# The expert stage: router-weighted rows accumulated in DRAM by one indirect transfer per expert, in place of a combine of gathers

### What is the reference?

```python
E, K, F, CAP = (64, 8, 192, 128)
xf = hidden_states.reshape(T, h)
scores = softmax(xf @ router_w.T)
topk_w, topk_idx = top_k(scores, K)
topk_w = topk_w / (topk_w.sum(axis=-1, keepdims=True) + 1e-20)
slot_expert = topk_idx.reshape(-1)
slot_token = repeat(arange(T), K)
onehot = one_hot(slot_expert, E)
pos = (cumsum(onehot, axis=0) * onehot).sum(-1) - 1
valid = pos < CAP
dest = where(valid, slot_expert * CAP + pos, E * CAP)
buf = zeros((E * CAP + 1, h)).at[dest].set(xf[slot_token])
xb = buf[:E * CAP].reshape(E, CAP, h)
hmid = silu(einsum('ech,ehf->ecf', xb, w_gate)) * einsum('ech,ehf->ecf', xb, w_up)
yb = einsum('ecf,efh->ech', hmid, w_down).reshape(E * CAP, h)
yb = concatenate([yb, zeros((1, h))])
slot_out = yb[dest] * topk_w.reshape(-1)[:, None]
out = zeros((T, h)).at[slot_token].add(slot_out)
...
x = x + _L0_ffn_ref(_layernorm(x), ...)
```

### What was edited?

Two DRAM arrays of 640 rows hold running sums; the first begins as the residual, the second as zeroes, and rows 512 to 639 take what is not wanted. The token matmul also brings each slot's router weight, in three bf16 parts, so it has five columns, and the token number is now one row of that product. `h` is multiplied by the weight, so that an expert's output rows are ready to be added. After each expert, GpSimd issues an indirect transfer that adds its 128 rows in DRAM to the rows of their tokens, to the two sums in turn; each waits until the one two experts before has landed. An empty slot gets an index past the last token: the gather skips it, and the sum takes it into row 512 + slot. The gathers of the combine, and the arithmetic for their addresses, are gone; behind the loop both sums are loaded in four tiles each and added.

```diff
...
-    NONE = E * CAP
+    OUT_OF = 1024
...
-    xn_rows, y_rows = dram["xn_rows"], dram["y_rows"]
+    xn_rows, sums = dram["xn_rows"], [dram["sum0"], dram["sum1"]]
...
+        share = m.sb("share", [P, NT, E])
+        share_e = m.sb("share_e", [P, E, NT, 3], BF16)
+        iota_s, limit = m.sb("iota_s", [P, CAP]), m.sb("limit", [P, 1])
+        tok = [m.sb(f"tok{i}", [P, NT, 5], BF16) for i in range(2)]
...
+        row = [m.sb(f"row{i}", [P, 1], I32) for i in range(DEEP)]
+        found = [m.sb(f"found{i}", [P, 5]) for i in range(2)]
+        place = m.sb("place", [P, 1])
+        w = [m.sb(f"w{i}", [P, 1]) for i in range(DEEP)]
...
-                a = At(s, half, LAST)
-                if a.exists:
-                    wait_own(sp, S["y_copied"], a)
-                    sp.dma_start(y_rows[bass.ds(a.e * CAP, CAP), :], y[a.q][:, :]).then_inc(stored[a.q], 16)
-
-            steps(sp, body, 0, E + LAST)
+                if half is None and s == DEEP - 1:
+                    sp.dma_start(sums[0][0:TOK, :].rearrange("(t p) d -> p t d", p=P), g.x[:, :, :])\
+                      .then_inc(sums_begun, 16)
+                    sp.dma_start(sums[0][TOK:TOK + CAP, :], g.xn[:, 0, :]).then_inc(sums_begun, 16)
+
+            steps(sp, body, 0, E)
             sp.wait_ge(xn_stored, 16)
-            for q in range(DEEP):
-                sp.wait_ge(stored[q], 16 * E // DEEP)
+            sp.wait_ge(sums_begun, 32)
             sp.wait_ge(zero_stored, 16)
+            for i in range(2):
+                sp.wait_ge(added[i], 16 * E // 2)
+            for t in range(NT):
+                sp.dma_start(g.x[:, t, :], sums[0][t * P:(t + 1) * P, :]).then_inc(sums_loaded[t], 16)
+                sp.dma_start(other[:, t, :], sums[1][t * P:(t + 1) * P, :]).then_inc(sums_loaded[t], 16)
...
+            pool.dma_start(sums[1].rearrange("(t p) d -> p t d", p=P),
+                           zero[:, :].unsqueeze(1).broadcast_to((P, NT + 1, D))).then_inc(zero_stored, 16)
...
-                                            bass.IndirectOffsetOnAxis(idx[a.q][:, 0:1], 0))\
+                                            bass.IndirectOffsetOnAxis(idx[a.q][:, 0:1], 0),
+                                            bounds_check=TOK - 1, oob_is_err=False)\
                         .then_inc(gathered[a.q], 16)
-
-            steps(pool, body, 0, E)
-            pool.wait_ge(S["dest_ready"], 1)
-            for q in range(DEEP):
-                pool.wait_ge(stored[q], 16 * E // DEEP)
-            pool.wait_ge(zero_stored, 16)
-            for n in range(NT * K):
-                if n >= NG:
-                    pool.wait_ge(S["y_added"], n - NG + 1)
-                pool.indirect_dma_start(yg[n % NG][:, :], None, y_rows,
-                                        bass.IndirectOffsetOnAxis(dest[:, n // K, n % K:n % K + 1], 0))\
-                    .then_inc(y_gathered[n % NG], 16)
+                a = At(s, half, LAST)
+                if a.exists:
+                    if a.static and a.e == 0:
+                        pool.wait_ge(sums_begun, 32)
+                        pool.wait_ge(zero_stored, 16)
+                    wait_own(pool, S["row_ready"], a)
+                    wait_own(pool, S["y_copied"], a)
+                    wait_added(pool, a, 2)
+                    pool.sem_inc(S["add_begun"], 1)
+                    pool.indirect_dma_start(sums[a.p], bass.IndirectOffsetOnAxis(row[a.q][:, 0:1], 0), y[a.q][:, :], None,
+                                            compute_op=ALU.add).then_inc(added[a.p], 16)
+
+            steps(pool, body, 0, E + LAST)
...
+                    pe.wait_ge(S["onehot_ready"], a.e * 2 + 2)
+                    wait_before(pe, S["found_ready"], a, 1)
                     for t in range(NT):
-                        for part in range(2):
-                            last = mm(IDX[:, 0:1], onehot[a.p][:, t, :], tok[:, part, t:t + 1],
-                                      start=(t == 0 and part == 0), stop=(t == NT - 1 and part == 1))
+                        last = mm(IDX[:, 0:5], onehot[a.p][:, t, :], tok[a.p][:, t, :],
+                                  start=(t == 0), stop=(t == NT - 1))
...
-                    wait_dma(act, stored, a, back=DEEP)
+                    wait_added(act, a, DEEP)
...
-                c.link(V.max_index(chosen_u[:, t, :], top[:, t, :], score[:, t, :]))
...
+            dve.wait_ge(S["mask_ready"], 1)
+            c.link(V.tensor_tensor(share[:, :, :], score[:, :, :], mask[:, :, :], ALU.mult))
+            c.link(V.tensor_tensor(share[:, :, :], share[:, :, :], rtotal[:, :].unsqueeze(2).broadcast_to((P, NT, E)),
                                    ALU.mult))
-            c.link(V.tensor_copy(chosen[:, :, :], chosen_u[:, :, :]))
+            for k in range(3):
+                part = share_e[:, :, :, k].rearrange("p e t -> p t e")
+                c.link(V.tensor_copy(part, share[:, :, :]))
+                if k < 2:
+                    c.link(V.tensor_tensor(share[:, :, :], share[:, :, :], part, ALU.subtract))
...
+                    shares = share_e[:, :, :, :].rearrange("p e t k -> p (e t k)")[:, bass.ds(a.e * (3 * NT), 3 * NT)]
+                    V.tensor_copy(tok[a.p][:, :, 2:5], shares.rearrange("p (t k) -> p t k", k=3))\
+                     .then_inc(S["onehot_ready"], 1)
...
-                    V.tensor_copy(idx[a.q][:, :], IDX[:, 0:1]).then_inc(S["idx_ready"], 1)
+                    wait_both(dve, S["idx_ready"], a, 2)
+                    V.tensor_copy(found[a.p][:, :], IDX[:, 0:5]).then_inc(S["found_ready"], 1)
+                    wait_own(dve, S["found_ready"], a)
+                    V.scalar_tensor_tensor(out=place[:, :], in0=found[a.p][:, 0:1], scalar=found[a.p][:, 1:2],
+                                           in1=limit[:, :], op0=ALU.add, op1=ALU.min).then_inc(S["place_ready"], 1)
+                    wait_before(dve, S["h_ready"], a, DEEP)
+                    V.tensor_reduce(w[a.q][:, :], found[a.p][:, 2:5], AX.X, ALU.add).then_inc(S["idx_ready"], 1)
+                    wait_own(dve, S["place_ready"], a)
+                    wait_before(dve, S["row_ready"], a, DEEP)
+                    V.tensor_scalar(idx[a.q][:, :], place[:, :], float(OUT_OF), None, ALU.add)\
+                     .then_inc(S["idx_ready"], 1)
...
-                    V.tensor_tensor(h[a.p][:, :], th[a.p][:, :], GU[a.p][:, F:2 * F], ALU.mult)\
-                     .then_inc(S["h_ready"], 1)
+                    V.scalar_tensor_tensor(out=h[a.p][:, :], in0=th[a.p][:, :], scalar=w[a.q][:, 0:1],
+                                           in1=GU[a.p][:, F:2 * F], op0=ALU.mult, op1=ALU.mult).then_inc(S["h_ready"], 1)
+                    wait_added(dve, a, DEEP)
+                    V.tensor_copy(row[a.q][:, :], idx[a.q][:, :]).then_inc(S["row_ready"], 1)
...
             steps(dve, body, -1, E + LAST)
-            for n in range(NT * K):
-                t, k = n // K, n % K
-                dve.wait_ge(y_gathered[n % NG], 16 * (n // NG + 1))
-                if k:
-                    dve.wait_ge(S["y_added"], n)
-                V.scalar_tensor_tensor(out=g.x[:, t, :], in0=yg[n % NG][:, :], scalar=wk[:, t, k:k + 1],
-                                       in1=g.x[:, t, :], op0=ALU.mult, op1=ALU.add).then_inc(S["y_added"], 1)
+            for t in range(NT):
+                dve.wait_ge(sums_loaded[t], 32)
+                V.tensor_tensor(g.x[:, t, :], g.x[:, t, :], other[:, t, :], ALU.add)
...
+    for i in range(2):
+        dram[f"sum{i}"] = nc.dram_tensor(f"sum{i}", (TOK + 128, D), F32, kind="Internal").ap()
...
```

More of the change, by code:

```diff
@@ L1399, in expert_stage @@
         nmax, total, rtotal = m.sb("nmax", [P, NT]), m.sb("total", [P, NT]), m.sb("rtotal", [P, NT])
-        top, wk = m.sb("top", [P, NT, K]), m.sb("wk", [P, NT, K])
-        chosen_u, chosen = m.sb("chosen_u", [P, NT, K], U32), m.sb("chosen", [P, NT, K])
+        top = m.sb("top", [P, NT, K])
         mask, rank = m.sb("mask", [P, NT, E]), m.sb("rank", [P, NT, E])
@@ L1416, in expert_stage @@
         y = [m.sb(f"y{i}", [P, D]) for i in range(DEEP)]
-        zero = m.sb("zero", [1, D])
-        NG = 6
-        yg = [m.sb(f"yg{i}", [P, D]) for i in range(NG)]
+        zero = m.sb("zero", [P, D])
+        other = m.sb("other", [P, NT, D])
         IDX = g.bank[0]
@@ L1425, in expert_stage @@
         Y = [g.bank[6 + i] for i in range(2)]
-        rw_loaded, xn_stored, zero_stored = m.sem("rw_loaded"), m.sem("xn_stored"), m.sem("zero_stored")
+        rw_loaded, xn_stored, sums_begun = m.sem("rw_loaded"), m.sem("xn_stored"), m.sem("sums_begun")
+        zero_stored = m.sem("zero_stored")
         w_loaded = [m.sem(f"w_loaded{i}") for i in range(DEEP)]
         gathered = [m.sem(f"gathered{i}") for i in range(DEEP)]
-        stored = [m.sem(f"stored{i}") for i in range(DEEP)]
-        y_gathered = [m.sem(f"y_gathered{i}") for i in range(NG)]
+        added = [m.sem(f"added{i}") for i in range(2)]
+        sums_loaded = [m.sem(f"sums_loaded{i}") for i in range(NT)]
```

(69 more changed lines are left out.)

### What does the profiler show before the change?

One profiled execution on the slowest core, in us unless ns is written; L12 is line 12 of the kernel. 1 busy time (PEld: TensorE's weight loads), 2 busy tenths in 40 slices (PEclk: granted clock), 3 DMA queues, 4 the chain that ended last, 5 costly groups with the idle time before them and its releaser, 6 DMA issues. The chain is left out here.

```text
span 3030.1 us, 35239 instructions
## 1 busy us (share of the span) xinstructions
PE 2628.5 (87%) x12248; PEld 1906.1 (63%) x12252; DVE 1843.9 (61%) x2994; ACT 1266.3 (42%) x1792; POOL 1013.8 (33%) x736
## 2 busy tenths in 40 slices
PE   6979999999978689998069999999999999978946
PEld 4747777777774345554046777777777777754733
DVE  3735665656531333332468888888888888732767
ACT  3522222222210022222035777777777777752522
POOL 0011111110100111111524677666667677760002
PEclk8889998999968799999559999999999999988778
DMA  1020000000000379997440000000000000004000
GB/s 52 0 73 28 29 29 15 28 29 29 14 14 0 118 238 287 286 286 243 132 125 22 31 28 25 30 27 25 25 32 25 32 25 29 9 9 173 0 7 14
DMA packets 88106, 198.86 MB, mean 66 GB/s; under 512 B 11297, under 2 KB 30881, under 8 KB 87457
## 3 DMA queue, kind: packets, MB, share of 16 engines
q1 hardware_dynamic: 80256, 171.85, 18.0%
q0 software_dynamic: 7712, 25.17, 2.4%
HBM read 178.11 MB, written 18.88 MB: 65 GB/s over the span
## 5 line engine op out<-in xcount | busy, mean ns | idle before, releaser
L2508 DVE TENSOR_TENSOR lh_lo<-lh_e,lh_hi 128x1024 fp32r<-128x1024 f32 x256 | 446.3, 1744 | 40.2 <-ACT lh_e L2378 40.2
L2438 POOL TENSOR_TENSOR lh_acc<-lh_acc,lh_e 128x512 f32<-128x512 f32 x240 | 355.8, 1482 | 283.2 <-ACT lh_e L2378 273.3
L2441 POOL TENSOR_TENSOR lh_acc<-lh_acc,lh_e 128x512 f32<-128x512 f32 x240 | 387.0, 1613 | 18.8
L2489 DVE TENSOR_REDUCE lh_nmx<-psum 128x1 f32<-128x512 f32 x512 | 332.2, 678 | 82.0 <-PE psum L2203 82.0
L2375 ACT ACTIVATE lh_hi<-psum 128x1024 fp32r<-128x1024 f32 x256 | 262.3, 1024 | 247.6 <-PE psum L2221 247.5
L2369 ACT COPY psum<-lh_mrow 128x1024 f32<-128x1024 f32 x256 | 261.4, 1022 | 6.7
L2378 ACT ACTIVATE lh_e<-psum 128x1024 f32<-128x1024 f32 x256 | 260.7, 1018 | 3.7 <-POOL lh_acc L2441 3.7
L2232 PE MATMUL psum<-lh_hi,la_kv_hl 128*128 128x512 f32 x512 | 242.2, 473 | 0.5 <-ACT lh_cxT L2384 0.5
L702 PE MATMUL psum<-g_xT,dn_w 128*128 128x512 f32 x384 | 201.5, 654 | 20.8 <-DVE dn_A L1251 14.2
L1583 PE MATMUL psum<-moe_gu,moe_xgT 128*128 128x384 f32 x512 | 186.0, 508 | 31.7 <-issue 19.1
L2219 PE MATMUL psum<-lh_qh,la_kvT_hi 128*128 128x512 f32 x512 | 202.6, 396 | 0.0
(11 more groups left out here) (378 smaller groups left out, 5140.2 us busy)
## 6 DMA issues: line engine op xcount, KB each, us to landing
moe_gu<-in_L_ffn_gate_up SPq DMA_DIRECT2D x64, 768.0 KB, 5.3
moe_wd<-in_L_ffn_w_down SPq DMA_DIRECT2D x64, 384.0 KB, 6.2
dn_w<-in_L_attn_W_heads SPq DMA_DIRECT2D x16, 1024.0 KB, 5.5
y_rows<-moe_y SPq DMA_DIRECT2D x64, 256.0 KB, 6.7
lh_r<-in_L_xattn_Wq SPq DMA_DIRECT2D x16, 512.0 KB, 3.4
lh_r<-in_L_xattn_Wo SPq DMA_DIRECT2D x16, 512.0 KB, 3.3
lh_r<-in_L_xattn_w_kc_q SPq DMA_DIRECT2D x16, 384.0 KB, 3.1
kv_raw<-in_ctx SPq DMA_DIRECT2D x16, 256.0 KB, 2.7
```

The lines of the kernel that those rows point to most:

```text
L2438: nc.gpsimd.tensor_tensor(a, a, e[n % 2][:, 0, :], ALU.add).then_inc(S["summing"], 1)
L2441: nc.gpsimd.tensor_tensor(a, a, e[n % 2][:, 1, :], ALU.add).then_inc(S["summed"], 1)
L2489: V.tensor_reduce(nmx[:, t, c:c + 1], src[:, :], AX.X, ALU.max, negate=True).then_inc(S["max_done"], 1)
L2508: V.tensor_tensor(lo[n % 2][:, :, :], e[n % 2][:, :, :], hi[n % 2][:, :, :].bitcast(F32), ALU.subtract).then_inc(S["lo_ready"], 1)
```

### How long did it take before?

| | before |
|---|---|
| time, median of 3 (lowest to highest) | 3031.66 us (3027.41 to 3035.51) |
| the profiled execution: its own time, and its span | 3031.87 us, 3030.1 us |
| busy share of the span: TensorE, VectorE, ScalarE, GpSimd | 87%, 61%, 42%, 33% |
| weight loads of an expert, median from issue to landing over the kernel | 5.3 us (768 KB), 6.2 us (384 KB) |
| store of an expert's rows, the same | 6.7 us (256 KB) |

### Faster or slower?

The kernel now needs 1.7% less time.

| | before | after |
|---|---|---|
| time, median of 4 (lowest to highest) | 3029.53 us (3022.39 to 3035.51) | 2976.12 us (2974.47 to 2981.97) |
| span of the profiled execution | 3030.1 us | 2973.5 us |

The changed kernel takes 0.9826 of the time (95% interval 0.9804 to 0.9847): it is 53 us faster. The two traces, cut at the same events, say where the 56.7 us between the two profiled executions went.

What follows compares the result with a forecast made beforehand. TensorE was taken to pace the loop at 5.95 us an expert, with the combine behind it overlapped by nothing. Combine -37, loop -6 and head +4 summed to -39 us: 2993 us, range 2977 to 3050.

Steps and rivals of the forecast that it cites:

- The combine: Behind the expert loop: 51.3 us that nothing overlaps shrink to about 14.5 us of transfer, loads and one addition, -37 us.
- The loop: In each expert step: four token matmuls instead of eight, about -0.1 us a step, -6 us in all.
- The head: Before the expert loop: zeroes and copies for the sums compete with first weights, more VectorE work before the ranks, +4 us.
- the open term: Accumulating transfer in each expert step: twice a gather's cost, 1.33 us, queues at 5.6 us a step, still below TensorE.
- The strongest way to the other side: In the loop: accumulation costs four gathers (2.7 us) or lands after over two steps; step 6.9 us, +61 us, 3053 us.

### Why was the prediction partly wrong?

The forecast was 2993 us, 39 us faster, within 2977 to 3050; the kernel takes 2976.1 us and is 53 us faster. The main cause of the gain is what was named: the combine behind the expert loop, 32 gathers with 32 scaled additions that nothing overlapped. From the last output copy to the last addition the trace had 51.3 us before and has 15.3 us after, 36 us less. With the combine alone left out of the kernel before, the way from the last output copy to the next norm fell from 57.4 to 4.0 us and the kernel took 2974.5 us against 3033.0. What the forecast missed is mainly a block of VectorE work early in the loop that the change also removes (12.4 us).

- **The combine, forecast -37 us:** right, -36.05 us. What replaces it was put at 14.5 us and took 15.3. Two of its terms were off, and by luck in opposite directions: from the last copy to the first load, with the accumulating transfer in between, it took 5.8 us instead of 4, and the 2.1 MB of loads took 8.8 instead of 9.5; the last addition took 0.7.
- **The loop, forecast -6 us:** wrong, -18.1 us; this is the step that failed. The forecast priced a step in the middle of the loop, where the token matmuls went from eight to four and the step from 5.94 to 5.84 us, 57 times 0.10 us. It left out the block of 36 small VectorE operations for the combine's addresses, which the change removes and which lay in one step early in the loop. The block delayed a copy that TensorE waited for (7.54 us), and the next step ran at a granted clock of 0.63: 24.3 us for two steps that otherwise take 11.9. With the same operations spread over late steps of the kernel before, the way from the first to the last output copy fell from 383.60 to 371.19 us, so there they cost nothing. The whole time of that run, 0.9976 of before (0.9949 to 1.0004), is too coarse to show it.
- **The end of the stage, not in the forecast:** -4.4 us. Before, GpSimd's drain ended 4.4 us behind VectorE's last addition, and the next norm waited for it; after, it ends 8.7 us ahead of that addition. That the drain was the one waited for is read from its rows: the queues of all engines went on within 0.2 us of its end. Why it ended 8.0 us behind the preparation of its last gather stays open. Behind a single gather put at the very end of the changed kernel it took 3.3 us, and the norm's start moved from 1.68 to 2.00 us behind the last addition; with the combine left out, so without a row of 32 gathers, it took 8.4 us, though the last gather itself landed late there.
- **The head, forecast +4 us:** half of it, +2.1 us to the first gate and up matmul. The weights had time to land. TensorE waited for the first gather, and that came later by VectorE's longer chains: its one-hot matrix began 1.2 us later behind the norm, and the index chain added 0.7 us.
- **The accumulation, the open term:** its time stayed hidden, as forecast, though the estimate was low. The forecast put it at 1.33 us of the queues a step, twice a full gather, and the queues at 5.6 us. Measured: the indirect transfers take 32.2% of 250 us over 42.8 steps, 1.88 us; less half a full gather (0.33 us) that is an estimated 1.55 us for an accumulation, and 5.79 us a step for all. With a plain write in its place the indirect transfers took 1.07 us, so by the same subtraction the write costs 0.74 us, and the addition about doubles it. The Trainium skill ("DMA: Bandwidth & Descriptors", section "SDMA does more than copy") lists an addition, as an elementwise reduction of two streams, among the operations of a DMA engine's inline compute units. A second stream fits the rise from 0.74 to 1.55 us; no run here shows where the addition is done.
- **The strongest way to the other side, a step of 6.9 us set by the transfers:** did not come. It needed 2.7 us of the queues for an accumulation, or a landing later than two steps. The accumulations landed in 9.3 us, inside two steps of 5.84, and with plain writes the loop was not a hundredth of a microsecond shorter. But the margin was small: with empty slots gathered too, 0.31 us more a step (5.3% of 250 us over 42.8), TensorE waited longer for weights than its usual half microsecond in four steps, and the loop took 2.2 us more.

Measured by stretches: -36.05 for the combine, -4.4 for the stage's end, -12.4 for the address block, -5.7 for the shorter steps, +2.1 for the head: -56.4 us between the profiled executions, where the medians differ by 53.4. The stages that the change doesn't touch differ by +3.3 and -3.6 us between the two, and the remaining 3 us lie within what the times vary.

### What carries over to other kernels?

Price what a change removes at each place where it stood, not only in the typical step: a block of small operations on an engine that is mostly idle can cost its full length where another engine waits behind it in program order, and then some clock. If such a block must stay, cut it up and put it behind the copies that others wait for. A serial epilogue that gathers and sums can be traded for transfers that accumulate during the loop, as long as they land within the steps that their order allows and the queues are checked by whether anyone waits, not by their busy share. A pause that the trace puts down to a transfer costs only what it has over the pause that stands there anyway.

### What did the runs show of the hardware?

- An indirect transfer of 128 rows of 2 KB that adds in DRAM took about 1.55 us of the queues, a plain indirect write 0.74 us, both estimated by taking 0.33 us for the gather off the share of the indirect transfers; beside the weights of the loop they landed in 9.3 and 5.1 us.
- Behind a wait of 7.5 us TensorE went on at a granted clock of 0.50: four matmuls of 512 columns took 3.78 us, 1.88 at 1.00.
- The queues' share of 99% was no limit: the same loop went on at 104%, with waits for weights of at most 1.2 us.
- GpSimd's drain at the end of the stage ended 8.0 us behind the preparation of the last of 32 gathers, 4.3 us behind that of the last accumulation, and 3.3 us behind that of a single late gather. Counted from the landing of that last transfer it was 5.2, 1.0 and 1.0 us, and 2.7 us where the combine was left out.
